# Two gated layers with a decayed scan and a quantised feed-forward: per-engine lists of pieces, exponentials before the transpose, fused halves

**Profiler page.** How to read it: one execution, slowest core, us unless ns; L and a number is a source line. 1 busy time by engine, 2 the same in 40 slices (tenths; PEclk the granted TensorE clock), 3 DMA queues, 4 the chain that set the end, 5 groups by cost and what they waited for, 6 DMA issues and landing times.

```text
span 182.7 us, 2978 instructions
## 1 busy us (share of the span) xinstructions
PE 114.9 (63%) x750; PEld 81.5 (45%) x754; DVE 149.6 (82%) x349; ACT 119.4 (65%) x220; POOL 110.4 (60%) x251
## 2 busy tenths in 40 slices
PE   0168577562674877577556975968456958679451
PEld 0156466461222444344345965767213535447330
DVE  2577999995999799998684779997899999997710
ACT  7558564448497798889757486674437766667641
POOL 4434456438545777776644945565677788888621
PEclk9999999968768799999755798799785796966965
DMA  3999863000000000000001140000000000000010
GB/s 102 335 431 362 194 134 83 7 0 0 2 0 0 0 0 0 2 0 4 0 1 1 38 154 0 0 0 0 0 0 4 4 0 29 29 29 29 29 59 29
DMA packets 5450, 9.53 MB, mean 52 GB/s; under 512 B 2150, under 2 KB 4454, under 8 KB 4966
## 3 DMA queue, kind: packets, MB, share of 16 engines
q1 hardware_dynamic: 5438, 9.39, 17.0%
HBM read 8.34 MB, written 1.06 MB: 51 GB/s over the span
## 4 chain that ended last, share of the span: by engine, by line
DVE 34%; issue 19%; PE 15%; POOL 11%; ACT 10%; DMA 6%; SPq 1%; POOLq 1%; DVEq 1%; ACTq 0%
DMA W<-w 6%; PE pP L991 6%; DVE SC L629 4%; DVE AX L761 4%; DVE NR L644 3%; DVE XC L704 2%; PE pW L907 2%; PE pW L909 2%; DVE US L744 2%; DVE GS L740 2%; DVE FST L691 2%; ACT HM L535 2%; PE pP L907 2%; DVE ST L623 2%; DVE K L612 2%
## 5 line engine op out<-in xcount | busy, mean ns | idle before, releaser
L629 DVE TENSOR_TENSOR_SCAN SC<-DEC,EG 128x516 f32<-128x516 f32 x16 | 22.5, 1407 | 2.2 <-POOL EG L284 2.2
L991 PE MATMUL pP<-W0q,XQ 128*128 128x512 bf16 x60 | 17.9, 451 | 5.1 <-DVE XQ L731 5.1
L972 PE MATMUL pH<-I,HM 128*128 128x128 f16 (+1 forms) x128 | 11.8, 245 | 14.6 <-ACT HM L535 14.5
L907 PE MATMUL pP<-DIA,SC 128*128 128x128 f32 x64 | 15.4, 328 | 8.7 <-DVE SC L629 8.6
L991 PE MATMUL pP<-W1q,XQ 128*128 128x352 bf16 x64 | 16.3, 415 | 4.4 <-DVE XQ L731 4.2
L289 POOL TENSOR_TENSOR X<-X,Y 128x256 f32<-128x256 f32 (+1 forms) x16 | 14.0, 875 | 8.2 <-DVE Y L649 8.2
L907 PE MATMUL pW<-DIA,SC 128*128 128x128 f32 x64 | 14.3, 309 | 6.8 <-DVE SC L629 6.8
L386 POOL TENSOR_TENSOR H<-SIL,US 128x352 f32<-128x352 f32 x16 | 14.9, 932 | 5.5 <-ACT SIL L517 3.8
L549 ACT ACTIVATE HQ<-pH 128x1024 bf16<-128x1024 f16 (+1 forms) x16 | 16.2, 1012 | 3.1 <-PE pH L972 3.1
L761 DVE TENSOR_REDUCE AX<-H 128x1 f32<-128x1024 f32 (+1 forms) x16 | 16.6, 1038 | 1.8 <-POOL H L386 1.8
L972 PEld LDWEIGHTS pH<-I,HM 128*128 128x128 f16 (+1 forms) x128 | 9.1, 125 | 19.2 <-ACT HM L535 19.2
(11 more groups left out here) (115 smaller groups left out, 359.5 us busy)
## 6 DMA issues: line engine op xcount, KB each, us to landing
W<-w SPq DMA_DIRECT2D x3, 1024.0 KB, 12.4
W<-w_gu SPq DMA_DIRECT2D x1, 1408.0 KB
out<-X SPq DMA_DIRECT2D x8, 128.0 KB, 1.7
V<-ctx_t SPq DMA_DIRECT2D x1, 774.0 KB, 8.5
X<-x_in SPq DMA_DIRECT2D x1, 768.0 KB, 7.1
D<-w_dn SPq DMA_DIRECT2D x1, 704.0 KB, 24.3
S1b<-scales SPq DMA_DIRECT2D x1, 704.0 KB, 3.8
V<-ctx_t SPq DMA_DIRECT2D x1, 258.0 KB, 3.6
```

The lines of the kernel that those rows point to most:

```text
L629: v.tensor_tensor_scan(out=SC[:, p, :, :].rearrange("p k n -> p (k n)"), data0=DEC[:, layer, :, :, :].rearrange("p k c t -> p (k c t)"), d ...
L907: n.matmul(o, SC[:, p, kind, c * TP:c * TP + T], DIA[:, layer, 1 - kind, 0, c, :], start=True, stop=False)
L972: last = n.transpose(pH[0:k, j, :], low[:, 2 * j * k:2 * (j + 1) * k:2], I16[:, :])
L991: last = n.matmul(pP[h][:, kind, 0:half], XQ[:, p, c * 128:(c + 1) * 128], weight(kind, c, h), start=c == 0, stop=c == NCH - 1)
```

**Timings so far.**

- median of 3 runs: 183.99 us (182.8 to 185.02)
- the profiled execution, its own time: 184.49 us
- its span, first to last instruction: 182.7 us
- mean granted TensorE clock: 0.838
- the chain that ended last, by engine: DVE 34%, issue 19%, PE 15%, POOL 11%, ACT 10%, DMA 6%
- program: 2978 instructions

**Reference program.**

```python
# layer 0; layer 1 has the same recurrence under other names
def step(carry, kv_t):
    aa, bb, pp = carry
    kt, vt = kv_t
    ww = u + kt
    q = jnp.maximum(pp, ww)
    e1 = jnp.exp(pp - q)
    e2 = jnp.exp(ww - q)
    y_t = (e1 * aa + e2 * vt) / (e1 * bb + e2)
    ...
x = x + jnp.tanh(g_xattn[0]) * _L0_xattn_ref(..., _layernorm(x, axis=-1), ctx_2048)
x = x + jnp.tanh(g_ffn[0]) * _L0_ffn_ref(_layernorm(x, axis=-1), L0_ffn_w_gate, L0_ffn_w_up, L0_ffn_w_down)
x = x + jnp.tanh(g_xattn[1]) * _L1_xattn_ref(..., _layernorm(x, axis=-1), ctx_2048)
x = x + jnp.tanh(g_ffn[1]) * _L1_ffn_ref(_layernorm(x, axis=-1), L1_ffn_w_gate_up, L1_ffn_w_down)
# feed-forward 0: hidden 1024, ternary weights, 8-bit activations per token
# feed-forward 1: hidden 704, 8-bit weights per row, 8-bit activations per token
```

**Patch.** Each phase function becomes a set of small functions for one block, and every engine has one list of calls that covers the whole kernel, without loops, with pieces of neighbouring phases interleaved. The context arrives in token layout. The exponential is taken in token layout, with the mean and the deviation as shift and scale, and so are the products with the context; TensorE then transposes both with an identity that is shifted by one step of time, and the scan reads PSUM. The diagonals are multiplied in for the present term (in token layout, 256 wide) and the past term (from the scan). The product, silu and scaling of the feed-forward parts cover both halves in one instruction. The centring goes from VectorE to GpSimd, the last addition to `X` from VectorE to GpSimd, half of layer 1's weight rounding from ScalarE to GpSimd, and the scaling of layer 1's output from ScalarE and GpSimd to one instruction of VectorE. The epsilon terms are folded into the statistics as a further group. Many small buffers get a slot for each block.

The hardware loop and the steps of before, and what the lists of after look like (VectorE's, its first and last lines):

```diff
-        def phases(eng, steps, into_wkv=INTO_WKV):
-            for i in range(EDGE):
-                steps[0](i, i)
-            for k, step in enumerate(steps):
-                step(EDGE, EDGE)
-                with eng.Fori(EDGE + 1, L - 1, 2) as s:
-                    step(s, 4)
-                    step(s + 1, 5)
-                if k + 1 < len(steps):
-                    for is_new, i in (into_wkv if k == 1 else INTO_FFN):
-                        steps[k + is_new](*((i, i) if is_new else (L + i, L + i)))
-            for i in range(EDGE + 1):
-                steps[-1](L + i, L + i)
...
+        def after(eng, s, count):
+            if count > 0:
+                eng.wait_ge(s, count)
...
-            phases(dve, [with_w0(wkv(0)), with_scales(ffn(0)), wkv(1), ffn(1)], INTO_WKV_VECTOR)
...
+            w_stats(0, 0); w_moments(0, 0); w_stats(0, 1); consts(); w_moments(0, 1); decays(0); eye16()
+            decays(1); scan(0, 0); w_stats(0, 2); w_moments(0, 2); w_stats(0, 3); w_moments(0, 3); w_stats(0, 4)
+            w_moments(0, 4); scan(0, 1); residue(0, 0); w_stats(0, 5); newton(0, 0); w_moments(0, 5)
...
+            h_recip(1, 5); h_scale(1, 5); up_in_units(7); gate_in_units(7); h_absmax(1, 6); residual(1, 3)
+            h_recip(1, 6); h_scale(1, 6); residual(1, 4); h_absmax(1, 7); h_recip(1, 7); h_scale(1, 7)
+            residual(1, 5); residual(1, 6); residual(1, 7)
```

The recurrence, VectorE (K gone, the scan from PSUM):

```diff
-                        p, t = (m - 1) % 2, s - 1 + layer * L
-                        dve.wait_ge(s_rstd, t + 1)
-                        v.tensor_scalar(K[:, p, :], X[:, s - 1, :], MV[:, p, 0:1], RSTD[:, p, :], ALU.subtract,
-                                        ALU.mult).then_inc(s_k, 1)
...
-                        v.tensor_tensor_scan(out=SC[:, p, :, :].rearrange("p k n -> p (k n)"),
-                                             data0=DEC[:, layer, :, :, :].rearrange("p k c t -> p (k c t)"),
-                                             data1=EG[:, p, :, :].rearrange("p k n -> p (k n)"),
-                                             initial=0.0, op0=ALU.mult, op1=ALU.add).then_inc(s_scan, 1)
...
+            def scan(layer, b):
+                t = layer * L + b
+                p = t % 2
+                dve.wait_ge(s_eT, t + 1)
+                if b == 0:
+                    dve.wait_ge(s_dec, layer + 1)
+                after(dve, s_nd, t - 1)
+                v.tensor_tensor_scan(out=SC[:, p, :, :, :].rearrange("p k c t -> p (k c t)"),
+                                     data0=DEC[:, layer, :, :, :].rearrange("p k c t -> p (k c t)"),
+                                     data1=pE[p], initial=0.0, op0=ALU.mult, op1=ALU.add).then_inc(s_scan, 1)
```

ScalarE (exponential, silu):

```diff
-                    if has(m, 1):
-                        p, t = (m - 1) % 2, s - 1 + layer * L
-                        act.wait_ge(s_kT, t + 1)
-                        a.activation(EG[:, p, 1, :].rearrange("p (c t) -> p c t", c=NCH)[:, :, 1:TP],
-                                     pK[p][:, 0:C].rearrange("p (c t) -> p c t", c=NCH), ACT.Exp).then_inc(s_exp, 1)
...
-                def silu(s, m, h):
-                    if has(m, 1):
-                        p, t = (m - 1) % 2, s - 1 + layer * L
-                        act.wait_ge(s_unit, t + 1)
-                        if layer == 0:
-                            act.wait_ge(s_mm, 2 * t + h + 1)
-                            src = pP[h][:, 0, 0:half]
-                        else:
-                            act.wait_ge(s_gs, 2 * (s - 1) + h + 1)
-                            src = GS[:, h, :]
-                        a.activation(SIL[:, h, 0:half], src, ACT.Silu, scale=P1[:, p, 5:6]).then_inc(s_sil, 1)
...
+            def exponential(layer, b):
+                t = layer * L + b
+                act.wait_ge(s_nb, t + 1)
+                after(act, s_now, t - 2)
+                after(act, s_eT, t - 2)
+                a.activation(EG[:, t % 3, 1, :], X[:, b, :], ACT.Exp, scale=RSTD[:, t, :],
+                             bias=NB[:, t, :]).then_inc(s_exp, 1)
...
+            def silu(layer, b):
+                t, p = layer * L + b, b % 2
+                if layer == 0:
+                    act.wait_ge(s_ga, t + 1)
+                    act.wait_ge(s_un, b + 1)
+                    after(act, s_h, t - 1)
+                    a.activation(SIL[:, p, :], pG[:, :, :].rearrange("p h n -> p (h n)"), ACT.Silu,
+                                 scale=UN[:, b, 0:1]).then_inc(s_sil, 1)
+                else:
+                    act.wait_ge(s_gs, b + 1)
+                    act.wait_ge(s_m1, t + 1)
+                    a.activation(SIL[:, p, 0:HID1], SIL[:, p, 0:HID1], ACT.Silu, scale=M1[:, t, :]).then_inc(s_sil, 1)
```

GpSimd (the shift, the centring, the product, the last addition, weight rounding):

```diff
-                    if has(m, 0):
-                        p, t = m % 2, s + layer * L
-                        done = t + 1
-                        pool.wait_ge(s_mv, done)
-                        pool.sem_inc(s_pausep, 1)
-                        g.tensor_scalar(VE[:, p, :], MV[:, p, 1:2], 1.0, LN_EPS, ALU.mult, ALU.add).then_inc(s_ve, 1)
-                        pool.wait_ge(s_ve, done)
-                        g.tensor_tensor(RSTD[:, p, :], VE[:, p, :], minus_half[:, :], ALU.pow).then_inc(s_rstd, 1)
...
-                        p, t = (m - 1) % 2, s - 1 + L
-                        for h in range(2):
-                            pool.wait_ge(s_sil, 2 * t + h + 1)
-                            pool.wait_ge(s_us, 2 * (s - 1) + h + 1)
-                            pool.wait_ge(s_hT, t - 1)
-                            g.tensor_tensor(H[:, p, h * HALF1:(h + 1) * HALF1], SIL[:, h, 0:HALF1], US[:, h, :],
-                                            ALU.mult).then_inc(s_h, 1)
...
+            def w_shift(layer, b):
+                t = layer * L + b
+                pool.wait_ge(s_rstd, t + 1)
+                pool.sem_inc(s_pausep, 1)
+                g.tensor_scalar(NB[:, t, :], MV[:, t, 0:1], RSTD[:, t, :], -1.0, ALU.mult, ALU.mult).then_inc(s_nb, 1)
...
+            def x_centre(layer, b):
+                t = layer * L + b
+                pool.wait_ge(s_fmv, t + 1)
+                after(pool, s_qx, t - 3)
+                pool.sem_inc(s_pausep, 1)
+                g.tensor_scalar(XC[:, t % 4, :], X[:, b, :], -1.0, FMV[:, t, 0:1], ALU.mult, ALU.add).then_inc(s_xc, 1)
...
+            def product(b):
+                t, p = L + b, b % 2
+                pool.wait_ge(s_sil, t + 1)
+                pool.wait_ge(s_us, b + 1)
+                after(pool, s_hT, t - 1)
+                g.tensor_tensor(H[:, p, 0:HID1], SIL[:, p, 0:HID1], US[:, p, :], ALU.mult).then_inc(s_h, 1)
+
+            def add_ffn(b):
+                pool.wait_ge(s_os, b + 1)
+                g.tensor_tensor(X[:, b, :], X[:, b, :], OS[:, b % 2, :], ALU.add).then_inc(s_xf[1], 1)
+
+            def w0_round(w, half):
+                pool.wait_ge(s_wscale, 1)
+                pool.sem_inc(s_pausep, 1)
+                o = slice(half * HID0, (half + 1) * HID0)
+                g.tensor_scalar(W0[:, w, o], W0[:, w, o], wscale[:, w:w + 1], ROUND, ALU.mult, ALU.add).then_inc(s_wA, 1)
...
+            def w1_round(j):
+                pool.wait_ge(s_rcp, 1)
+                after(pool, s_w1t, j - 2)
+                pool.sem_inc(s_pausep, 1)
+                g.tensor_scalar(W1m[:, j % 3, 1, :], W1[:, 1, j, :], R1[:, NJ1 + j:NJ1 + j + 1], MAGIC, ALU.mult,
+                                ALU.add).then_inc(s_w1b, 1)
```

VectorE (centring gone, units and product over both halves, the output):

```diff
-                def centre(s, m):
-                    if has(m, 0):
-                        p, t = m % 2, s + layer * L
-                        dve.wait_ge(s_fmv, t + 1)
-                        v.tensor_scalar(XC[:, p, :], X[:, s, :], FMV[:, p, 0:1], None, ALU.subtract).then_inc(s_xc, 1)
...
-                def gate_scaled(s, m, h):
-                    if has(m, 1):
-                        p, t = (m - 1) % 2, s - 1 + L
-                        if m == 1 and h == 0:
-                            dve.wait_ge(s_sin, 32)
-                        dve.wait_ge(s_mm, 2 * t + h + 1)
-                        v.tensor_tensor(GS[:, h, :], pP[h][:, 0, 0:half], S1b[:, h, :], ALU.mult).then_inc(s_gs, 1)
-
-                def up_scaled(s, m, h):
-                    if has(m, 1):
-                        v.tensor_tensor(US[:, h, :], pP[h][:, 1, 0:half], S1b[:, 2 + h, :], ALU.mult).then_inc(s_us, 1)
...
-                def product(s, m, h):
-                    if has(m, 1):
-                        p, t = (m - 1) % 2, s - 1
-                        if m >= 3:
-                            dve.wait_ge(s_hT, t - 1)
-                        dve.wait_ge(s_mm, 2 * t + h + 1)
-                        dve.wait_ge(s_sil, 2 * t + h + 1)
-                        v.tensor_tensor(H[:, p, h * half:(h + 1) * half], SIL[:, h, 0:half], pP[h][:, 1, 0:half],
-                                        ALU.mult).then_inc(s_h, 1)
...
-                    if has(m, 4) and layer == 1:
-                        p = (m - 4) % 2
-                        dve.wait_ge(s_oc, s - 4 + 1)
```

(157 more changed lines are left out.)

1116 lines of the change are left out of this document (511 added, 605 removed).

**After the run.** The edit saved 20.9% of the run time.

| | before | after |
|---|---|---|
| median | 184.12 us (4 runs, 182.8 to 185.02) | 145.53 us (145.49 and 145.57; with all 4 runs 147.47) |
| ratio | | 0.7908, 95% interval 0.7826 to 0.7991 |
| the profiled execution: time, span | 184.49, 182.7 us | 145.57, 143.6 us |
| mean granted TensorE clock | 0.838 | 0.954 |
| VectorE busy, idle in the span | 149.6, 33.1 us | 121.7, 21.9 us |

Ratios leave out disturbed executions, over 1.5% longer than the fastest of the same kernel (149.37 and 573.51 us of after and, further down, 158.74 and 158.85 us with VectorE work put back, 167.24 and 167.83 us with one parted border, 211.04 us in the old order of steps); medians count all runs where nothing else is said.

A forecast was written before the change was run, and what follows sets the result against it. VectorE was taken to bound the kernel, busy 149.6 of 182.7 us; 23 us less leaves about 126 us, plus idle near 33 us gives a span of about 160 us, timed 1 to 2 us above; predicted 161 us, range 150 to 173.

The forecast's parts named there:

- no net gain: Overlapping phases: fills some waits, but engines near 115 us in strict order add others; VectorE idle stays near 33 us.
- 23 us off VectorE: Sum of VectorE work removed: 9.9 + 7.9 + 2.3 + 1.2 + 2.1 us, leaving about 126 us busy.
- the normalised block and the centring: VectorE: normalised K goes, 9.9 us; centring XC moves to GpSimd, 7.9 us.
- the two scalings: Layer 1's gate and up scaling on VectorE: 32 calls on 352 columns become 16 on 704, 14.2 instead of 16.5 us.
- the product: Layer 0's product on VectorE: falls from 11.0 to about 9.8 us.
- the last addition: VectorE's last addition to X, 5.5 us, moves away; a 256 wide PSUM read, 0.42 us each, replaces it, saving 2.1 us.
- The strongest way to the other side: Longer path to the scan, fixed orders stall, VectorE idle doubles to over 60 us: 188 us; slower by over 1% given 0.05.
- GpSimd was put at 115 us: GpSimd's busy time: gains 16 centrings, about 7 us, and eight additions, loses tiny scalar pieces; estimated 115 us.
- the eight additions: GpSimd receives eight additions besides the centrings, within its estimated 115 us; no separate size in the text.
- TensorE kept room: TensorE gets shift multiplications for the K transposes and keeps room; no time given.

**Why the prediction was wrong.**

The prediction said 161 us, 150 to 173; the kernel takes 145.5 us. The direction was right, and so was it that VectorE is the busiest engine and loses work; the gain was 1.7 times the forecast. But the reason given, less work on VectorE, does not bring that direction by itself: the same pieces in the old order of steps are 12% slower than before.

**The main cause of the gain, and the step that failed.** The prediction kept VectorE's idle time at 33 us and took "no net gain" from phases that overlap. That is the failed step: the idle time fell by 11.2 us, to 21.9 us. It makes the larger part of the 16 us by which the span of 143.6 us lies under the 160 us of the prediction; the other 5 us are work that it did not count.

The main cause of the gain is the new order of the pieces: without it, the time that less work frees on VectorE turns into waits. One part is the overlap of phases. The kernel after with each engine's list parted at the three phase borders, and otherwise unchanged, takes 176.3 us instead of 145.5 us; with only the border between the two layers parted it takes 161.9 us. So 176.3 - 145.5 = 31 us hang on lists that cross the borders; without them the gain over 184.1 us is 7.8 us instead of 38.6. The other part is the order inside the phases: the same pieces in the old order of steps, which overlaps three steps at each border, took 208.7 us, 32 us more than the new order with parted borders. (The kernel before had some overlap of its own, three steps at each border, so the 31 us are the price of all overlap in the new kernel, not of what was added to the old one. A lower granted clock is in it, 0.88 against 0.954: TensorE was busy 8 us longer.) What the overlap fills is seen in VectorE's idle time: 21.9 us, against 49.7 us with parted borders and 33.1 us in the kernel before. In the stretches of 20 us around the border of the two layers VectorE works 19.65 us and more, with parted borders 7.85 us in the stretch from 80 to 100 us.

**Less VectorE work.** The prediction took 23 us off VectorE, 27.9 us went. The groups that it named measured 17.8 us for the normalised block and the centring (as said), 2.0 for 2.3 in the two scalings, 0.8 for 1.2 in the product, 1.7 for 2.1 in the last addition: 22.3 us. It left out the scan (22.5 to 19.5 us), the copies of the rounded activations of layer 1 that went to ScalarE (2.2 us), and the half of layer 0's weight rounding that went to GpSimd, whose rows fell from 2.6 to 1.7 us. It left out a loss too: the refinement of the reciprocal, unchanged, rose from 7.5 to 9.3 us.

**What a microsecond of removed work is worth.** The prediction counted it in full. In the new order work put back did cost that: with the centring and a write of the normalised block on VectorE again, 11.4 us more busy time, the span was 11.0 us longer (by the timed runs, 9 and 11 us). In the old order it did not come back in full: with the same two groups left out, 13.4 us less busy time on VectorE, the span was 6.3 us shorter, and 3 us by the ratio of the timed runs. The rest turned into waits, most of all for GpSimd's product ahead of the scan (8.4 us for 2.2). With the new pieces in the old order of steps the kernel took 208.7 us, longer than before, because VectorE was idle for 78.7 us, 20.0 us of it in waits for the shift on TensorE and 18.6 us for the centring and a magnitude on GpSimd. So a busy share of 82% on VectorE, as the page of the profile gave it before, does not say what less work will bring; that hangs on the order. With the same pieces VectorE was busy 62%, 71% and 85% in the three orders.

**The loss that was feared.** The strongest way to the other side, fixed orders that stall on one another and double VectorE's idle time, for 188 us, did not happen in this order, but was real: the same pieces in the old order of steps show it, with 78.7 us of idle time and 208.7 us, and its largest wait is the one that was named, of the scan for the shift (20.0 us).

**The other engines.** GpSimd was put at 115 us and is busy 106.5 us: the centring cost 8.1 us for 7 predicted, and the eight additions 5.7 us, but its old scaling of the output (5.8 us), which the prediction did not take off, went. Its product of layer 1's feed-forward part fell from 14.9 to 13.4 us, the one with the context rose from 11.1 to 11.9 us. TensorE kept room, as said: 104.8 us. Its shift and diagonal multiplications take 58.0 us where transposes and diagonals took 65.8 us. The mean granted clock rose from 0.838 to 0.954. How much of the gain that is alone was not tried.

**The loops** are no cause: the kernel before with its loops written out took 183.6 us.

The Trainium skill, page "Perfetto Trace Analysis", section "Optimization Strategy", says that where the most loaded engine changes over time, interleaving those regimes can help. The traces agree: in the stretch around the border of the two layers ScalarE was the busiest engine before, with 15.4 of 20 us against VectorE's 14.2; after, VectorE works 19.65, and parting this border cost 16.4 us. The same page, section "Identifying the Most-Contended Engine", tells the reader to optimise the engine with the highest occupancy first; here that alone, in the old order, gave 6.3 us of span for 13.4 us of work.

**What to carry to other kernels.**

Before pricing removed work on the busiest engine, ask whether the order lets that engine use the time: look where it idles, and at which waits would take the removed instruction's place. Work moved to other engines adds waits between them to each block's chain. Here it paid only in an order with enough other work between a piece and the one that needs it: 145.5 us against 208.7 us with the same pieces. A phase border in a software pipeline is a drain and a fill, and here three of them were worth 31 us. Parting an order again, with all pieces kept, is a cheap way to price overlap.

**What the runs showed of the hardware.**

One VectorE instruction can take three times as long beside GpSimd. The centring XC of before, 256 columns from SBUF to SBUF, took 343 ns at the least, 354 in the median and 1106 at the most. Timeline of VectorE of before (start, us):

```profile
139.68 1.11 DVE L704 TENSOR_SCALAR XC<-X,FMV 128x256 f32<-128x256 f32 x1
```

and of GpSimd of before in the same stretch:

```profile
139.71 0.93 POOL L386 TENSOR_TENSOR H<-SIL,US 128x352 f32<-128x352 f32 x1 [0.31 <-DVE FMV L698]
```

XC ends at 140.79 us, 0.15 us after GpSimd's product (140.64 us). Not every GpSimd instruction does that: at 59.10 us XC took 0.34 us, all of it beside a one-column power instruction on GpSimd (59.08 to 59.64 us).

The scan shows the effect too. With both inputs in SBUF it took 1.21 to 1.23 us where no GpSimd instruction was under way at its start, and 1.41 to 1.75 us where one was; with one input in PSUM it takes 1.18 to 1.22 us beside any of them (count, then ns least, median, most; first before, then after).

```profile
L629 DVE TENSOR_TENSOR_SCAN SC<-DEC,EG x16: 1209/1418/1755, 10.1 to 123.6; 128x516 f32<-128x516 f32 x16
```

```profile
L574 DVE TENSOR_TENSOR_SCAN SC<-DEC,pG x16: 1182/1220/1221, 9.3 to 98.9; 128x512 f32<-128x512 f32 x16
```

That is the 3.0 us of the scan which the prediction missed (four of 516 columns went as well). The reverse stands in before too: the scan at 123.63 us took 1.22 us, and GpSimd's addition that began 0.16 us after it took 1.58 us, where its shortest takes 0.72 us.

The Trainium skill, page "SBUF — State Buffer", section "Who interferes with whom", says that VectorE and GpSimd share a pair of SBUF ports, that the first to start holds it for its whole instruction, and that a VectorE instruction with two SBUF inputs, or one in a two-port mode, needs it, while one with a single SBUF input outside those modes does not. The traces agree for the scans, in both directions. For XC, which has one tensor input, they agree with the 1.11 us against 0.35 us only if it ran in a two-port mode, which no row names; its record starts 0.03 us ahead of GpSimd's, so who came first is not seen there; and that the one-column power instruction did not hold XC up does not fit "for its whole instruction".

So the mean of a row is the cost in its old surroundings, and may differ in new ones: the normalised block took 618 ns in the mean before, and 553 ns when written by the new kernel; before, it took 400 to 410 ns where no GpSimd instruction was under way at its start. The refinement Y, with two inputs in SBUF, went the other way, from 470 to 582 ns, up to 1.29 us beside GpSimd's rounding of weights.

TensorE's granted clock fell to its lower level, 0.50 or 1.2 GHz, after stretches in which TensorE had much idle time. Around the middle border of the kernel with all borders parted (columns: stretch, length, PE, PEld, DVE, ACT, POOL with counts, granted clock, DMA share, GB/s):

```profile
82.00:84.00 2.00, 0.94 (x8) 0.59 (x7) 1.89 (x5) 1.62 (x3) 0.56 (x1) 0.96 0.03 0
84.00:86.00 2.00, 1.19 (x8) 0.69 (x8) 0.38 (x2) 1.01 (x3) 1.73 (x4) 0.50 0.00 0
...
98.00:100.00 2.00, 2.00 (x10) 1.91 (x10) 1.21 (x2) 1.34 (x3) 1.97 (x4) 0.50 0.00 0
102.00:104.00 2.00, 2.00 (x19) 1.95 (x18) 1.71 (x5) 1.15 (x3) 1.12 (x3) 1.00 0.34 123
```

In the kernel after it was 1.00 from 80 to 100 us, with 19.8 us of TensorE work. The clock did not come back each time that TensorE had more work: with the same pieces in the old order of steps it stayed at 0.50 from 145 us to the end at 206 us, and TensorE worked 4.82 of the 5 us from 170 us on. Eight matmuls of 256 columns took 1.92 us at 0.50 and 1.05 us at 1.00.
